# A recurrence's solve loop: one dependence name per head group, and interleaved work queued half a step later

**Profiler page.** How to read it: one execution, slowest core, us unless ns; L and a number is a source line. 1 busy time by engine, 2 the same in 40 slices (tenths; PEclk the granted TensorE clock), 3 DMA queues, 4 the chain that set the end, 5 groups by cost and what they waited for, 6 DMA issues and landing times.

```text
span 6488.3 us, 87813 instructions; the slowest of 8 cores (6415.1 to 6488.3 us)
## 1 busy us (share of the span) xinstructions
PE 4132.6 (64%) x30797; PEld 2759.2 (43%) x30797; DVE 2343.1 (36%) x4899; ACT 1929.3 (30%) x3475; POOL 432.4 (7%) x408
## 2 busy tenths in 40 slices
PE   0265656566666666656666665656666647787778
PEld 0143535343434343434444343534343425555555
DVE  0253535353534444443535353535354411000010
ACT  0133332323232323232333333232323212222222
POOL 0010100000000000000101010100000000000000
PEclk9766666666666666666666676667667668888889
DMA  9601010102010101111010101010101040000000
GB/s 112 145 20 46 20 66 1 65 1 65 1 66 6 61 24 42 33 33 46 20 46 20 46 20 62 4 66 1 66 1 46 12 125 27 27 27 27 27 27 27
DMA packets 92517, 255.89 MB, mean 39 GB/s; under 512 B 11531, under 2 KB 14252, under 8 KB 89270
## 3 DMA queue, kind: packets, MB, share of 16 engines
q1 hardware_dynamic: 91382, 229.29, 10.6%
q0 software_dynamic: 704, 20.97, 2.8%
HBM read 233.45 MB, written 58.72 MB: 45 GB/s over the span
## 4 chain that ended last, share of the span: by engine, by line
PE 49%; DVE 20%; ACT 11%; issue 8%; DMA 6%; another core or an unknown queue 3%; SPq 1%; DVEq 1%; ACTq 0%; POOL 0%; POOLq 0%
PE PB L84 49%; DVE Pm_sb L84 6%; DVE X_sb L84 3%; DVE Lam L84 2%; ACT U_sb L84 2%; DVE lncol L84 2%; DMA Wbuf<-wbf_Wk 1%; ACT L84 1%; ACT v_bf L84 1%; DMA x_sb<-x2scratch 1%; SPq L84 1%; DVE Bm L84 1%; DVE scrA L84 1%; DMA x2scratch<-x_sb 1%
## 5 line engine op out<-in xcount | busy, mean ns | idle before, releaser
L84 ACT CAST U_sb<-PB 128x512 bf16<-128x512 f32 x1024 | 598.8, 585 | 1395.3 <-PE PB L84 1354.4
L84 PE MATMUL PB<-U_sb,consts 128*128 128x128 bf16 x3584 | 611.6, 257 | 108.0 <-ACT U_sb L84 108.0
L84 DVE CAST X_sb<-PB 128x512 bf16<-128x512 f32 x640 | 439.4, 686 | 661.0 <-PE PB L84 661.0
L84 PE MATMUL PB<-U_sb,Pm_sb 128*128 128x128 bf16 x3584 | 605.3, 258 | 41.6 <-DVE Pm_sb L84 39.0
L84 DVE CAST Pm_sb<-PB 128x512 bf16<-128x512 f32 x768 | 519.2, 683 | 171.6 <-PE PB L84 171.4
L84 PE MATMUL PB<-lnT,Wbuf 128*128 128x256 bf16 x2048 | 357.2, 343 | 300.3 <-DMA Wbuf<-wbf_Wk 160.3
L84 PE MATMUL PB<-X_sb,Pm_sb 128*128 128x128 bf16 x2048 | 224.2, 240 | 410.2 <-DVE Pm_sb L84 410.2
L84 PEld LDWEIGHTS PB<-U_sb,consts 128*128 128x128 bf16 x3584 | 419.3, 117 | 137.9 <-issue 128.5
L84 PE MATMUL PB<-W_bf,hfm 128*128 128x512 bf16 x2048 | 448.3, 381 | 14.3 <-ACT hfm L84 14.3
L84 PEld LDWEIGHTS PB<-U_sb,Pm_sb 128*128 128x128 bf16 x3584 | 420.5, 118 | 61.9 <-issue 59.5
L84 PEld LDWEIGHTS PB<-lnT,Wbuf 128*128 128x128 bf16 x2048 | 244.8, 121 | 413.8 <-issue 343.6
(11 more groups left out here) (153 smaller groups left out, 6433.0 us busy)
## 6 DMA issues: line engine op xcount, KB each, us to landing
Wbuf<-wbf_Wv SPq DMA_DIRECT2D x128, 256.0 KB, 4.8
Wbuf<-wbf_Wo SPq DMA_DIRECT2D x128, 256.0 KB, 4.7
Wbuf<-wbf_Wq SPq DMA_DIRECT2D x15, 2048.0 KB, 8.4
Wbuf<-wbf_Wk SPq DMA_DIRECT2D x120, 256.0 KB, 5.6
wbf_w<-w POOLq DMA_DIRECT2D x2, 8192.0 KB, 79.2
x_sb<-x SPq DMA_DIRECT2D x32, 512.0 KB, 8.6
x2scratch<-x_sb SPq DMA_DIRECT2D x32, 512.0 KB, 2.9
W_bf<-wbf_w SPq DMA_DIRECT2D x64, 256.0 KB, 6.5
```

The source lines that it names most:

```text
L84: inst = getattr(e, fname)(*args, **kw)
```

**Old kernel.**

| | us |
|---|---|
| median of the runs before | 6477.5 |
| the profiled execution's own time | 6490.05 |
| its span on the slowest core | 6488.3 |
| spans of the eight cores | 6415.1 to 6488.3 |
| TensorE matmul busy | 4132.6 (64%) |
| VectorE (DVE) busy | 2343.1 (36%) |
| ScalarE (ACT) busy | 1929.3 (30%) |
| GpSimd (POOL) busy | 432.4 (7%) |

**Computes.**

```python
def step(S, inp):
    g, a_t, b_t, k_t, v_t, q_t = inp
    bS = jnp.einsum('bhk,bhkv->bhv', b_t, S)
    S = jnp.exp(g)[..., None] * S + a_t[..., None] * bS[:, :, None, :] + k_t[..., None] * v_t[:, :, None, :]
    o = jnp.einsum('bhk,bhkv->bhv', q_t, S)
    return (S, o)
...
x = x + _L0_attn_ref(_layernorm(x, axis=-1), ...)
x = x + _L0_ffn_ref(_layernorm(x, axis=-1), ...)
```

**Patch.** U keeps its one tile but gets a dependence name for each group of four heads (`tUg[0]` and `tUg[1]` in place of `tU`), in the copies and in every matmul that reads U. And the batch of seven recorded operations, which was queued at the head of a level, ahead of its U copies, is now queued at the foot of the level, behind its P copies. The batches and their order are unchanged.

```diff
             U_sb, tU = mk(ctxA, "U_sb", [128, 1024], BF16)
+            tUg = [tU, Buf("U_sb_g1")]
...
                         for lev in range(7):
-                            for _ in range(nper):
-                                if pending:
-                                    a_, k_ = pending.pop(0)
-                                    b.op(*a_, **k_)
                             for g in range(2):
                                 b.op("S", "copy", U_sb[:, g * 512:(g + 1) * 512],
                                      UBs[g][0][:],
-                                     reads=[UBs[g][1]], writes=[tU])
+                                     reads=[UBs[g][1]], writes=[tUg[g]])
...
                                          IDB, U_sb[:, hh * 128:(hh + 1) * 128],
                                          start=True, stop=False,
-                                         reads=[tconsts, tU], writes=[tUB], inc=False)
+                                         reads=[tconsts, tUg[g]], writes=[tUB], inc=False)
...
-                                         reads=[Pm_sb[g][1], tU], writes=[tUB],
+                                         reads=[Pm_sb[g][1], tUg[g]], writes=[tUB],
...
                                     b.op("V", "tensor_copy", Pm_sb[g][0][:],
                                          PBs[g][0][:],
                                          reads=[PBs[g][1]], writes=[Pm_sb[g][1]])
+                            for _ in range(nper):
+                                if pending:
+                                    a_, k_ = pending.pop(0)
+                                    b.op(*a_, **k_)
                         for g in range(2):
                             b.op("S", "copy", U_sb[:, g * 512:(g + 1) * 512],
                                  UBs[g][0][:],
-                                 reads=[UBs[g][1]], writes=[tU])
+                                 reads=[UBs[g][1]], writes=[tUg[g]])
...
-                                     reads=[tHQ, tU], writes=[tOB], inc=False)
+                                     reads=[tHQ, tUg[g]], writes=[tOB], inc=False)
...
-                                     reads=[tAtm, tU], writes=[tSB], inc=False)
+                                     reads=[tAtm, tUg[g]], writes=[tSB], inc=False)
```

More of the change, by code:

```diff
@@ L916, in build_program @@
                         if last_macro and cc == 0:
-                            tap("U", U_sb[:], [tU])
+                            tap("U", U_sb[:], [tUg[0], tUg[1]])
                         for g in range(2):
```

**Outcome.** The edit hardly moved the run time (-0.38%).

The kernel after took 6442.59 us (median of 43 runs), the kernel before beside it 6459.76 us (median of 42). The ratio is 0.9962, with a 95% interval of 0.9945 to 0.9978: about 0.4%, or 25 us, faster. Ratios leave disturbed runs out, so they need not be the quotient of the medians.

A forecast was written before the change was run, and what follows sets the result against it. The prediction took a chunk as a serial loop between TensorE, VectorE and ScalarE. From 6477.5 us, a gain of 102 us behind level 6 and a loss of 91 us behind level 0 gave 6466 us, range 6390 to 6535.

The forecast's parts named there:

- The net: Whole kernel: a gain of 102 us and a loss of 91 us nearly cancel, leaving it 11 us faster, 6466 us.
- The gain behind level 6: After the last solve matmul: group 0's copy runs under group 1's matmuls, saving about 1.6 us in 64 chunks, 102 us.
- ScalarE's copies end the wait only behind the last level: Levels 1 to 4: TensorE waits for P copies, U copies are early; the split of U's name acts behind the last level.
- The loss behind level 0: Between U copies of levels 0 and 1: batch 0's 6.3 us chain costs 2.3 or 1.5 us a chunk, 91 us.
- Later batches fall into slack: Batches after batch 0, queued at the foot of their levels: claimed to fall into slack, with no loss counted.
- The strongest way to the other side: TensorE's clock falls where idle time goes, so the tail's gain halves while the loss stays whole: 6518 us.

**Why the prediction was right in its sum and half as large as the truth in both terms.**

The main cause: the change holds two opposite effects, each about twice as large as forecast, and they leave 0.4% of gain (ratio 0.9962). The names for the two head groups alone make the kernel 3.4% faster (6268.65 us, ratio 0.9659). The later place of the batches alone makes it 2.4% slower (6645.29 us, ratio 1.0237), and it is the first batch that does it: with that one batch put back ahead of level 0, the changed kernel took 6303.94 us (ratio 0.9683). A core solves 64 chunks of positions, each in seven levels (0 to 6); in 48 of them the batches of the next chunk's operations are interleaved.

**The net, 11 us faster forecast, 25 us measured: right, but by errors that cancelled.** A gain of 102 us and a loss of 91 us were forecast. In the traces they are 219 and 194 us of the attention part. Both terms were too small by the same factor of two, and that they were so alike is luck. 6466 us was forecast and 6442.59 us measured, within the range of 6390 to 6535 us.

**The gain behind level 6: right in mechanism, mis-sized.** The prediction said that group 0's U copy would run under group 1's matmuls and take 1.6 us per chunk out of TensorE's wait, 102 us. The time to the first reading of the final U fell from 1.73 to 0.50 us, 1.2 us per batched chunk: the 0.5 us that stay are mostly two matmuls' own time, which the sum took for wait. Over the 64 chunks that is some 80 us. What the sum left out is larger: the output and state matmuls behind the wait became 1.7 us shorter per batched chunk (7.83 to 6.14 us with the names alone), at equal work, 94 us over all chunks. With the names alone the granted clock in the output matmuls is 0.92, before it was 0.53. That this is the clock and not the order was shown by filling the wait: the kernel before with five useless matmuls put into its 1.7 us wait, which stays, took 6378.16 us against 6522.03 us for the kernel before beside it (ratio 0.9785), and its output and state matmuls took 6.31 us on average. In one chunk its output matmuls took 3.11 us at a clock of 1.00 in place of 4.61 us at 0.50. And where the clock is at one level throughout, output and state take 5.52 us at 1.00 with the names and 5.53 us without them, and 7.91 us at 0.50.

**"ScalarE's copies end the wait only behind the last level": nearly.** With the names used in the levels but not in the tail the attention part was still 58 us shorter than before (4723.7 against 4781.6), 0.34 us of it per batched chunk in levels 1 to 3 and 0.30 us in levels 4 to 6. The chunks in which the clock stayed at 1.00 separate the two causes. In levels 1 to 3 they take 12.71 us with one name and with two: there the copies are early, as the prediction said, and the 0.34 us came with the clock (0.83 to 0.89 from level 1 to 2). In levels 4 to 6 they take 6.97 us with one name and 6.73 us with two: 0.24 us, 12 us in 48 chunks, are the earlier start of group 0's matmuls, and the sum had put them at nothing.

**The loss behind level 0: right in mechanism, and half of it was missing.** The prediction put a chain of 6.3 us, exponentials on ScalarE and products on GpSimd, between the U copies of levels 0 and 1, and the loss at 2.3 us in the second chunk and 1.5 us in the first. In the second chunk level 0 to 1 went from 4.41 to 6.79 us, and over all second and third chunks of a macro step the mean loss is 2.1 us. In the first chunks it is 3.2 us (4.74 to 7.95): a table load of 1.28 us, which before stood ahead of level 0's copies, now stands in the chain, and was not counted. The mean over the batched chunks is 2.5 us, against 1.9 forecast. Behind it come some 1.5 us that the sum did not have. The three levels after the stand take 14.88 us, against 13.70 us without the move, and the clock from level 1 to 2 is 0.55 in place of 0.89. Filling TensorE's stand shows the cause again: the changed kernel with five useless matmuls ahead of level 1's keeps its 7.2 us for level 0 to 1, but its three levels behind take 13.26 us at a clock of 0.95 from level 1 to 2, and the ratio to before is 0.98. 48 x (2.5 + 1.5) is 192 us, and the attention parts of the changed kernel and of the one with the names alone differ by 194 us. 91 us was forecast.

**"Later batches fall into slack": right for the order, not for the clock.** With batch 0 put back the rest of the move costs 0.58 us per batched chunk, 28 us, and the ratio (0.9683) can't be told from that of the names alone (0.9659). Where the clock stays at 1.00, levels 1 to 3 and 4 to 6 take 12.71 and 6.73 us with and without the move, so these batches do fall into slack. What the move costs here it costs through the clock; why the clock is lower there was not tested.

**The strongest way to the other side had the clock's sign wrong.** The prediction let TensorE's clock fall where its idle time goes, so that the gain would be halved. The runs show the reverse: with less idle time the clock of the cores rose, from between 0.728 and 0.738 before to between 0.763 and 0.768 with the names alone, and the gain doubled. The Trainium skill has this direction, on the page "TensorE: Matmul & The Clock Gate", in the section "HAM oscillation — how this bites in real kernels": a wait, there for a DMA and longer than the one here, lets the clock fall, and the work behind it begins at the low rate. The traces agree, and show it for a shorter wait: 4.61 us at 0.50 behind a wait of 1.71 us (1.32 us of it idle), 3.11 us at 1.00 behind a filled one.

**What to carry to other kernels.**

When a change removes or adds a wait of TensorE, price the matmuls behind the wait as well: read the granted clock of the stretch behind it, and if it is 0.5, count that stretch at the other level too. Here the clock was most of what both terms lacked: 94 us of the gain and some 70 us of the loss. Before operations of a later stage are interleaved into a loop, follow each engine's queue: a chain that bounces between two engines (here exponentials on ScalarE and products on GpSimd over one scratch tile) belongs where its engine has nothing else to do, and not between two copies that TensorE needs. And a change in two parts should be timed in two parts: the names alone, without the move, are 3% faster than both.

**What the runs showed that I had not expected.**

Useless matmuls made the kernel faster. 320 matmuls of 512 columns on constants, five in the 1.7 us wait of each chunk, brought 2.2% (ratio 0.9785, 0.9719 to 0.9851). The clock does not follow every wait in the same way: in the kernel with the move alone the output matmuls behind an idle wait of 1.72 us had a mean clock of 0.71, against 0.53 in the kernel before with the same wait. What decides this was not tested.
